# Message pass of a graph network: the nodes' one-hots move from VectorE to ScalarE, and one node sum is taken ahead of the bias additions

## The reference, cut to the layer that the change touches

Four graph layers follow one another over 12,500 nodes and 200,000 edges; the change acts in the first, where every edge makes a message from its source node and its features, and each node sums the messages that reach it.

## Time and profile before

| what | value |
|---|---|
| median of 3 runs | 17775.23 us (17724.06 to 17779.02) |
| the profiled execution's own time | 17795.68 us |
| its span in the trace | 17793.9 us |
| TensorE busy | 10810.9 us (61%) |
| VectorE busy | 10635.2 us (60%) |
| ScalarE busy | 2575.9 us (14%) |
| GpSimd busy | 12705.5 us (71%) |

### The profile page before, as it was taken

One profiled execution on the slowest core, in us unless ns is written; L12 is line 12 of the kernel. 1 busy time (PEld: TensorE's weight loads), 2 busy tenths in 40 slices (PEclk: granted clock), 3 DMA queues, 4 the chain that ended last, 5 costly groups with the idle time before them and its releaser, 6 DMA issues. The chain is left out here.

```text
span 17793.9 us, 257667 instructions
## 1 busy us (share of the span) xinstructions
PE 10810.9 (61%) x55629; PEld 8587.6 (48%) x55629; DVE 10635.2 (60%) x39352; ACT 2575.9 (14%) x6436; POOL 12705.5 (71%) x13124
## 2 busy tenths in 40 slices
PE   3444354799999259999677774444446777644444
PEld 1111110677777235555566664333336666633333
DVE  7666797899999776666444446444444444344444
ACT  0000000444444124444100000000000000000000
POOL 4777767666666777777777777777746777667775
PEclk7555555999999679999755556555555555555555
DMA  3111110233333212222422224222232222322224
GB/s 119 37 37 37 43 38 29 83 94 94 94 94 93 36 43 52 52 52 52 61 52 52 52 52 81 52 52 52 52 59 60 52 52 52 47 62 52 52 52 70
DMA packets 912575, 1045.38 MB, mean 59 GB/s; under 512 B 451104, under 2 KB 720296, under 8 KB 909602
## 3 DMA queue, kind: packets, MB, share of 16 engines
q0 software_dynamic: 446464, 793.91, 19.9%
q1 hardware_dynamic: 463586, 242.56, 4.9%
q10 hardware_dynamic: 2240, 6.40, 0.1%
HBM read 909.11 MB, written 132.86 MB: 59 GB/s over the span
## 5 line engine op out<-in xcount | busy, mean ns | idle before, releaser
L1525 DVE TENSOR_TENSOR acc<-acc,pair 128x128 f32 (+1 forms) x9984 | 3286.7, 329 | 5131.5 <-PE pair L973 3572.5
L973 PE MATMUL pair<-work 128*128 128x128 f32 x16640 | 3901.2, 408 | 4016.0 <-DMA work<-h_rows,idx 1932.3
L670 POOL DMA_INDIRECT work<-h_rows,idx x4992 | 4770.7, 956 | 1580.7 <-issue 1282.1
L973 PEld LDWEIGHTS pair<-work 128*128 128x128 f32 x16640 | 3364.8, 300 | 4367.8 <-issue 3797.2
L656 POOL DMA_INDIRECT work<-tab_p,idx x1664 | 1656.4, 995 | 811.0 <-issue 460.3
L670 POOL DMA_INDIRECT work<-l3a_rows,idx x1664 | 1579.6, 949 | 754.3 <-issue 391.1
L636 POOL DMA_INDIRECT rec_d<-work,small x1568 | 1530.1, 976 | 682.1 <-issue 662.9
L670 POOL DMA_INDIRECT work<-l3b_rows,idx x1664 | 1581.2, 950 | 595.1 <-issue 389.3
L1514 DVE TENSOR_SCALAR work<-consts,loc 128x128 f32<-128x128 f32 x6656 | 1486.5, 298 | 686.6 <-DVE acc L1525 685.1
L1009 PE MATMUL pair<-work,rel 128*128 128x512 bf16 x4992 | 1152.1, 381 | 0.0
L1111 PE MATMUL pair<-w1b,work 128*128 128x256 f32 x3328 | 1008.8, 385 | 54.7 <-DVE work L1639 34.6
(11 more groups left out here) (258 smaller groups left out, 14224.7 us busy)
## 6 DMA issues: line engine op xcount, KB each, us to landing
work<-h_rows,idx POOLq DMA_INDIRECT x4992, 2.6
rec_d<-acc SPq DMA_DIRECT2D x8, 3762.0 KB, 46.2
acc<-rec_d SPq DMA_DIRECT2D x13, 2304.0 KB
work<-rec_d SPq DMA_DIRECT2D x208, 144.0 KB, 2.4
work<-tab_p,idx POOLq DMA_INDIRECT x1664, 3.0
work<-l3a_rows,idx POOLq DMA_INDIRECT x1664, 2.5
work<-l3b_rows,idx POOLq DMA_INDIRECT x1664, 2.5
rec_d<-work,small POOLq DMA_INDIRECT x1568
```

Source lines behind the costliest of these rows:

```text
L670: pool.indirect_dma_start(out=ring_128[:, slot, :], out_offset=None, in_=TABLES[n][:, :], in_offset=bass.IndirectOffsetOnAxis(ap=idx[:, t: ...
L973: last = mm(pair[h][:, at + c * P:at + (c + 1) * P], ring_128[:, slot + c, :], cols(sel_p[s], c), start=True, stop=True)
L1525: return v.tensor_tensor(dst, dst, srcv, ALU.add)
```

```diff
+            def choices(q, b):
+
+                wait(act, sums_in_psum, q - 1)
+                for c in range(4):
+                    last = nc.scalar.activation(cols(sel[b], c), iota, ACT.Abs, bias=loc[:, bass.ds(q * 4 + c, 1)], scale=-1.0)
+                last.then_inc(distances, 1)
+                act.wait_ge(distances, q + 1)
+                nc.scalar.activation(sel[b], sel[b], ACT.Relu, bias=ones_f[:, 0:1], scale=-1.0).then_inc(sel_ready, 1)
+
             def tile16(j):
                 for s in range(4):
                     q = 4 * j + s
+                    if inside(q + 1):
+                        choices(q + 1, (s + 1) % 2)
                     if inside(q + 3):
                         copy_eaT(q + 3, (s + 1) % 2)
                     act.wait_ge(z_scaled, q + 1)
...
             act.wait_ge(rec_ends_clear, 1)
+            act.wait_ge(columns_ready, NRB)
+            choices(0, 0)
             copy_eaT(0, 0)
...
-                    def choice(c):
-                        return v.tensor_scalar(cols(sel[b], c), iota, loc[:, bass.ds(q * 4 + c, 1)], None, ALU.is_equal)
-
-                    choice(0)
-                    choice(1)
                     chain = iter(())
                     if inside(q + 1):
                         dve.wait_ge(squares, q + 2)
                         chain = deviations(1 - b)
+
+                    def add(c):
+                        if inside(q - 1):
+                            if c == 0:
+                                dve.wait_ge(sums_in_psum, q)
+                            else:
+                                dve.wait_ge(sum_stored, 4 * (q - 1) + c)
+                            add_sum(1 - b, c, pair[0][:, :], 2).then_inc(sum_stored, 1)
+                        take(chain)
+
+                    take(chain)
+                    add(0)
                     dve.wait_ge(z_free, q + 1)
                     for c in range(4):
-                        take(chain)
                         o = cols(zn[b], c, HID)
                         last = v.tensor_tensor(o, o, rows256[:, 2, :], ALU.add)
-                    last.then_inc(z_scaled, 1)
+                        if c == 3:
+                            last.then_inc(z_scaled, 1)
+                        take(chain)
+                    for c in range(1, 4):
+                        add(c)
                     if inside(q - 1):
-                        dve.wait_ge(sums_in_psum, q)
-                    for c in range(4):
-                        if inside(q - 1):
-                            add_sum(1 - b, c, pair[0][:, :], 2).then_inc(sum_stored, 1)
-                        take(chain)
-                        if c == 0:
-                            choice(2)
-                            take(chain)
-                        elif c == 1:
-                            choice(3).then_inc(sel_ready, 1)
-                            take(chain)
-                        if inside(q - 1):
-                            dve.wait_ge(sum_stored, 4 * (q - 1) + c + 1)
+                        dve.wait_ge(sum_stored, 4 * q)
                     if inside(q - 1):
                         dve.sem_inc(sums_added)
```

More of the change, by code:

```diff
@@ L306, in build @@
         squares = sem("squares")
+        distances = sem("distances")
         z_scaled = sem("z_scaled")
```

## The result

The changed kernel took 17,642.64 us in the median (17,635.78 to 17,644.70 in 4 runs) against 17,775.83 us: a ratio of 0.9931, with a 95% interval of 0.9913 to 0.9950, or 133 us less. In the two profiled executions the message pass, from the first scaling to the last, shrank from 3187.2 to 5844.0 us (2656.8 us) to 3187.1 to 5699.9 us (2512.8 us). That is 144 us of the 151 us by which the two spans differ; over 416 steps it is 6.39 us a step before and 6.04 us after.

A forecast was written before the change was run, and what follows sets the result against it. The prediction took the edge-sum loop, TensorE and the gathers to bound a step near 5.9 us, 6.1 us with uneven steps. Saving 0.28 us x 416, about 115 us, gave 17,660 us, range 17,590 to 17,735.

The forecast's parts named there:

- The loop from one edge sum to the next at 5.9 us, 6.1 us with uneven steps: Message pass: edge sum, eight VectorE additions and return to TensorE take 5.9 us; uneven steps make it 6.1 us.
- 0.3 us for additions that wait for each other: Term of the edge-sum loop in a message-pass step: about 0.3 us for VectorE additions waiting for each other.
- the predicted range: Time of the whole changed kernel: 17,590 to 17,735 us around 17,660 us.
- The one-hots leave VectorE, and ScalarE has room: Message pass: one-hots made a step ahead leave the path; ScalarE gains 1.65 us, 4.65 us in all, fitting a step.
- The feared reload of ScalarE's table: Rival: two 1.28 us table loads a step put ScalarE at 7.2 us, kernel about 18,110 us; chance of slower 0.08.
- VectorE would be left with 4.9 us a step: Message pass: moving four 0.26 us one-hots takes 1.05 us from VectorE's 5.95 us busy, leaving some 4.9 us.
- TensorE, at 5.79 us busy, close behind: Message pass before the change: VectorE bounds the step at 5.95 us busy, TensorE close behind at 5.79 us.
- TensorE's idle 0.33 us: Message-pass step shown before the change: TensorE idles only 0.33 us, from last node addition's end to next edge sum.
- That the first node addition ahead of the biases matters: Message-pass loop: eight additions of 0.41 us, four biases now between the node additions, take 3.3 us.

## Why the prediction was right, and which of its steps were not

**The main cause.** A step of the message pass became 0.35 us shorter, 6.39 to 6.04 us, which over 416 steps is 144 us of the profiled stage, beside 133 us in the medians of the whole. Before, VectorE's own line of operations set the step: TensorE waited for its node additions in 401 of 416 steps, 193 us in all, and none of these additions waited for TensorE. That line became shorter because the four one-hots left it and, at the same time, the ten short operations of the deviation were dealt out one behind each long operation. With the one-hots moved alone, and short ones two in a row, the kernel took 17,747 us (6.31 us a step, 0.9983 of the time before); with the same short ones dealt out, and every node addition still behind the biases, it took 17,600 us (6.03 us, 0.9919), as fast as the whole change (0.9931) within the intervals.

**The loop from one edge sum to the next at 5.9 us, 6.1 us with uneven steps: right.** The prediction took as its path the edge sum, eight additions on VectorE and the next edge sum into the same buffer. Its terms were 2.02 us for the sum, 0.1 us to the first addition, 3.6 us for eight additions with their waits, 0.21 us back. Measured in one step: 2.02, 0.14, 3.60 and 0.21 us, together 5.97 us; the mean step was 6.04 us. In 288 of 414 steps this loop is closed, the first addition right behind the edge sum and the next edge sum right behind the last addition. The unevenness comes from one step in four, 6.46 us in the mean, where VectorE waits about 0.5 us before the scaling. One term held by an order that the prediction did not look at: 0.3 us for additions that wait for each other fits node additions 0.55 us apart, with one short operation between them. With two in a row they stood 0.75 and 0.73 us apart in the mean, and the whole gain was 33 us, outside the predicted range. So the size came out by the right path, but with luck in that term.

**The one-hots leave VectorE, and ScalarE has room: right.** It was argued that ScalarE's share fits into the step and stays off the path. With no one-hots made after the first two steps the kernel took 17,638 us, 6.06 us a step, no less than with them. The size was off: 1.65 us a step was estimated, ScalarE's busy time rose by 1.81 us, and in one step the five operations ran 2.03 us from the first start to the last end, of which the neighbours overlap a part. An absolute value of 128x128 is listed with 0.39 us and starts every 0.30 us, and the maximum over 128x512 takes 0.72 us. The estimate drew a line through a copy of 256 columns and a Gelu of 1024, and these new operations read their bias from a column of numbers. The Trainium skill, "ScalarE: Activation LUTs", section "What ACT_TABLE_LOAD costs", gives about 280 ns + 0.833 ns for each column with such a bias, and about 93 ns of overlap back to back; by that an estimate is 387 ns and 706 ns, and the trace agrees with 390 and 722 ns.

**The feared reload of ScalarE's table: did not come.** The stage holds one table load of 1.28 us before and after, with absolute value, maximum, Gelu, square and copy in turn. The same page of the Trainium skill, section "Table sets: the hidden batching unit", says that the cheap functions, absolute value and relu among them, are in every set; the trace agrees for this set.

**VectorE would be left with 4.9 us a step: wrong.** This step took 1.05 us, the listed durations of four one-hots, off its busy time; the sum of the loop did not need it. Those durations overlap with the operations behind them. VectorE's busy time fell by 216 us, 0.52 us a step, to 5.44 us. From start to start, the two one-hots behind the scaling took 0.39 us together and the other two 0.20 us each: 0.79 us. Only 0.35 us of these came back in the mean step. Behind the scaling VectorE now waits for the edge sum. Node additions that wait for each other stand 0.55 us apart though a one-hot no longer separates them (0.69 us with it). And from the last addition to the next scaling it is 0.14 us longer (0.97 against 0.83 us), as two short operations now stand in a row there.

**TensorE, at 5.79 us busy, close behind: right, but it does not set the step.** With one of its eight hidden products left out (0.43 us a step) the step stayed at 6.03 us, 17,638 us in all. With the bias additions over half the columns it fell to 5.86 us (17,553 us), and only then the same product brought 0.10 us (5.76 us, 17,511 us). So VectorE's additions bind, and TensorE, with the gathers beginning to show, follows some 0.18 us below. One reading was off: the prediction counted TensorE's idle 0.33 us from the end of the last node addition. It counts from TensorE's own last product; from the last addition to the edge sum it was 0.21 us, the figure that the sum used.

**That the first node addition ahead of the biases matters: not so.** The prediction took the order as a part of the path (four biases now between the additions) and did not see what the order does to the short operations. The early addition put back gave no loss (17,600 us). VectorE's operations show why: ahead of the biases the addition saves 0.14 us of waiting between two additions, but VectorE then waits 0.19 us more before it, for the edge sum. Put back, no addition waits for the edge sum, and VectorE's own line alone is as long as the loop. The new order alone, with the one-hots on VectorE, brought 35 us (17,745 us, 6.30 us a step), and the move alone 33 us. Only together they gave 133 us: a one-hot that leaves helps if what it leaves behind is not a wait.

**Where the dealing out gains.** From the one-hots moved alone to the short operations dealt out, the mean step lost 0.28 us. The two pairs of short operations between the node additions gave 0.36 us, and the first short operation, which no longer waits behind the scaling, 0.14 us. Their new places gave 0.23 us back: 0.09 us ahead of the first node addition and 0.14 us behind the last.

**Left open.** Whether an early addition would pay with TensorE's edge sum made shorter was not tried.

## What to carry to other kernels

Count what an operation takes on an engine's line from its start to the next start, not by its listed duration, and ask what stands there when it is gone: an operation between two dependent short ones may only hide their wait. When work is moved off an engine that is paced by its own dependent chain, deal out the rest of the chain again, one short operation behind each long one. When two engines hand one buffer back and forth, look for waits both ways: an operation moved forward may only come to stand at the other engine's result. To test whether an engine binds, shorten its long operations rather than take one out, or the cut itself may turn into a wait.

## What the runs showed of the hardware that was not expected

- Two short dependent operations of VectorE (128x4) in a row start 0.20 us apart (0.31 us behind the last node addition), though each follows a long independent one after only 0.33 us and is followed after 0.07 us. Leaving out a whole 0.41 us addition between two of them shortened that stretch by 0.08 us in the mean.
- Node additions of 0.41 us with one short operation between them start 0.54 to 0.57 us apart when each waits for the end of the one before; bias additions with the same short operation between them and no such wait start 0.41 us apart, and so does a bias addition behind a node addition. The Trainium skill, "VectorE: DVE Perf Modes", section "The DRAIN you can't avoid", says that eight copies took the same time with a semaphore after each as with one after the last, so that it costs nothing extra there; here an addition that waits for the one before starts some 0.14 us later, and the measurement decides for this case.
- Four operations of ScalarE on 128x128 with a bias column, listed with 0.39 us each, take 1.28 us together.
